# Cross-attention sums: the small keys' matmuls as 32 by 32 tiles, half of the channels shifted by one column group

### Which function is being tuned?

```python
q = (x @ Wq).reshape(B, N, HEADS, hd).transpose(0, 2, 1, 3)
k = (context @ Wk).reshape(B, M, HEADS, hd).transpose(0, 2, 1, 3)
v = (context @ Wv).reshape(B, M, HEADS, hd).transpose(0, 2, 1, 3)
scores = jnp.einsum('bhid,bhjd->bhij', q, k) * scale
scores = jnp.where(context_mask[:, None, None, :], scores, max_neg)
attn = jax.nn.softmax(scores, axis=-1)
out = jnp.einsum('bhij,bhjd->bhid', attn, v)
out = out.transpose(0, 2, 1, 3).reshape(B, N, DIM)
return out @ Wo
```

### What was edited?

The full matmul over chunk 0 becomes four tiles of 32 rows by 32 columns per half `g`. All column tiles of both halves come first, then all small tiles. The second half's channels go to column group `(j + 1) % 4`, so the result's partitions are shifted by 32 in that half, and `Wo`'s second half of rows is loaded with the same shift. The two halves of a sum lie in two PSUM banks (4 and 5 for the denominators, 6 and 7 for the values) instead of one, and the transposed second norm goes to bank 3. The small values (`V2`) and ones (`O2`) are kept compact: 64 and 32 elements per partition instead of 256 and 128.

```diff
-                vec.scalar_tensor_tensor(out=V2[par][:], in0=ps[:, 2, D:2 * D].rearrange("p (h i) -> p h i", h=H),
-                                         scalar=column(VALID2, b), in1=HM16[:, :, None].broadcast_to([P, H, HD]),
+                if only(b, 0):
+                    dve.wait_ge(g_c, 11)
+                vec.scalar_tensor_tensor(out=V2[par][:].rearrange("p g a i -> p (g a) i"), in0=ps[:, 2, D:D + 2 * 2 * HD].rearrange("p (q i) -> p q i", i=HD),
+                                         scalar=column(VALID2, b), in1=A4[:, :, None].broadcast_to([P, 4, HD]),
                                          op0=ALU.mult, op1=ALU.mult).then_inc(v_v2, 1)
...
-                vec.scalar_tensor_tensor(out=o2[:], in0=ps[:, 4, :], scalar=-1.0, in1=rden[:], op0=ALU.mult, op1=ALU.mult).then_inc(v_o2, 1)
+                vec.scalar_tensor_tensor(out=o2[:].rearrange("p (g n) -> p g n", g=2), in0=ps[:, 6:8, 0:N], scalar=-1.0,
+                                         in1=rden[:].rearrange("p (g n) -> p g n", g=2), op0=ALU.mult, op1=ALU.mult).then_inc(v_o2, 1)
...
-            for n, w in enumerate((wout, wq, wo)):
+            for n, w in enumerate((wout, wq)):
                 act.dma_start(wa[:, (3 + n) * KC * D:(4 + n) * KC * D].rearrange("p (k n) -> p k n", k=KC),
                               w.rearrange("(k p) n -> p k n", p=P)).then_inc(ld_w, 16)
+            act.dma_start(wa[:, 5 * KC * D:5 * KC * D + D], wo[0:P, :]).then_inc(ld_w, 16)
+            act.dma_start(wa[32:P, 5 * KC * D + D:6 * KC * D], wo[P:2 * P - 32, :]).then_inc(ld_w, 16)
+            act.dma_start(wa[0:32, 5 * KC * D + D:6 * KC * D], wo[2 * P - 32:2 * P, :]).then_inc(ld_w, 16)
...
-                sc.activation(rden[:], ps[:, 5, :], ACT.Ln).then_inc(a_ln, 1)
+                sc.activation(rden[:].rearrange("p (g n) -> p g n", g=2), ps[:, 4:6, 0:N], ACT.Ln).then_inc(a_ln, 1)
...
-                        last = te.matmul(ps[c, 2, D:2 * D].rearrange("p (g c) -> p g c", g=2)[:, :, c], ctxT[:, k, JA:JP + JB],
+                        last = te.matmul(ps[c, 2, D:D + 64].rearrange("p (g c) -> p g c", g=2), ctxT[:, k, JA:JP + JB],
                                          wv2[:, k, :].rearrange("p (g c) -> p g c", g=2)[:, :, c], start=(k == 0), stop=(k == 1))
...
+            def home(j, g):
+
+                c = (j + g) % NPAIR
+                return slice(32 * c, 32 * c + 32)
+
             def denominators(b, par):
 
                 pe.wait_ge(g_one, b + 1)
+                pe.wait_ge(a_e, exps_until(b, 0))
                 for g in range(2):
-                    o = slice(g * N, (g + 1) * N)
                     for j in range(NPAIR):
-                        if g == 0:
-                            pe.wait_ge(a_e, exps_until(b, max(2, 1 + j)))
-                        te.matmul(ps[32 * j:32 * j + 32, 5, o], O1[par][:].rearrange("p a i -> p (a i)"), expT[:, 1 + j, g, :],
+                        if g == 0 and j > 1:
+                            pe.wait_ge(a_e, exps_until(b, 1 + j))
+                        te.matmul(ps[home(j, g), 4 + g, 0:N], O1[par][:].rearrange("p a i -> p (a i)"), expT[:, 1 + j, g, :],
                                   start=True, stop=False)
-                    last = te.matmul(ps[:, 5, o], O2[par][:], expT[:, 0, g, :], start=False, stop=True)
+                for g in range(2):
+                    for j in range(NPAIR):
+                        last = te.matmul(ps[home(j, g), 4 + g, 0:N], O2[par][32 * j:32 * j + 32].rearrange("p a i -> p (a i)"),
+                                         expT[32 * j:32 * j + 32, 0, g, :], start=False, stop=True)
                 last.then_inc(p_den, 1)
 
             def weighted_values(b, par):
...
                 for g in range(2):
-                    o = slice(g * N, (g + 1) * N)
                     for j in range(NPAIR):
-                        te.matmul(ps[32 * j:32 * j + 32, 4, o], V1[par][:, g * NPAIR + j].rearrange("p a i -> p (a i)"),
+                        te.matmul(ps[home(j, g), 6 + g, 0:N], V1[par][:, g * NPAIR + j].rearrange("p a i -> p (a i)"),
                                   expT[:, 1 + j, g, :], start=True, stop=False)
-                    last = te.matmul(ps[:, 4, o], V2[par][:, g * HG:(g + 1) * HG].rearrange("p h i -> p (h i)"), expT[:, 0, g, :],
-                                     start=False, stop=True)
+                for g in range(2):
+                    for j in range(NPAIR):
+                        last = te.matmul(ps[home(j, g), 6 + g, 0:N], V2[par][32 * j:32 * j + 32, g].rearrange("p a i -> p (a i)"),
+                                         expT[32 * j:32 * j + 32, 0, g, :], start=False, stop=True)
                 last.then_inc(p_av, 1)
...
                 if s:
                     pe.wait_ge(v_xn[1], b + 2)
-                    transpose_tiles(6, xn2, p_xn[1])
+                    transpose_tiles(3, xn2, p_xn[1])
...
                     pe.wait_ge(a_xn[1], b + 2)
-                    ge(pe, v_o2, b + 1)
+                    ge(pe, v_rd, 2 * b + 2)
                     queries(4, 4, xn2T, v_xl[1], b + 2, p_q2)
```

More of the change, by code:

```diff
@@ L110, in attention_phase @@
         BM = sb("BM", [P, P], F32)
-        HM16 = sb("HM16", [P, H], F32)
+        A4 = sb("A4", [P, 4], F32)
         A2 = sb("A2", [P, 2], F32)
@@ L180, in attention_phase @@
         O1 = [sb(f"O1{i}", [P, 2, HD], F32) for i in range(2)]
-        V2 = [sb(f"V2{i}", [P, H, HD], F32) for i in range(2)]
-        O2 = [sb(f"O2{i}", [P, P], F32) for i in range(2)]
+        V2 = [sb(f"V2{i}", [P, 2, 2, HD], F32) for i in range(2)]
+        O2 = [sb(f"O2{i}", [P, 2, HD], F32) for i in range(2)]
         q2T = [sb(f"q2T{i}", [P, KC, N], F16) for i in range(2)]
@@ L396, in ones_columns @@
                                    column(VALID1, b).broadcast_to([P, 2 * HD]), ALU.mult)
-                pool.tensor_tensor(O2[par][:], BM[:], column(VALID2, b).broadcast_to([P, P]), ALU.mult).then_inc(g_one, 1)
+                pool.tensor_tensor(O2[par][:], A2[:, :, None].broadcast_to([P, 2, HD]), column(VALID2, b)[:, :, None].broadcast_to([P, 2, HD]),
+                                   ALU.mult).then_inc(g_one, 1)
             def picks(b, par):
@@ L422, in _ @@
             pool.tensor_copy(BM[:].rearrange("p (h i) -> p h i", h=HG), HM[:, :, None].broadcast_to([P, HG, HD]))
-            pool.tensor_copy(HM16[:].rearrange("p (g h) -> p g h", g=2), HM[:, None, :].broadcast_to([P, 2, HG]))
             pool.tensor_copy(A2[:], HM[:, 0:2]).then_inc(g_c, 1)
@@ L427, in _ @@
                 pool.tensor_tensor(A2[:], A2[:], HM[:, 2 * j:2 * j + 2], ALU.add).then_inc(g_c, 1)
+            gp.wait_ge(g_c, 10)
+            pool.tensor_copy(A4[:].rearrange("p (g a) -> p g a", g=2), A2[:, None, :].broadcast_to([P, 2, 2])).then_inc(g_c, 1)
             gp.wait_ge(a_mk, 2)
@@ L445, in score_constants @@
                                        pattern=[[-2, 2], [-1, 2], [0, JA]], channel_multiplier=1).then_inc(g_c, 1)
-                    gp.wait_ge(g_c, 11 + j)
-            gp.wait_ge(ld_w, 16 * 8)
+                    gp.wait_ge(g_c, 12 + j)
+            gp.wait_ge(ld_w, 16 * 10)
             def body(b, par, h):
@@ L655, in exact_quotient @@
                 ge(dve, a_o2T, b)
-                vec.tensor_tensor(o2[:], ps[:, 5, :], rden[:], ALU.mult).then_inc(v_rd, 1)
+                vec.tensor_tensor(o2[:].rearrange("p (g n) -> p g n", g=2), ps[:, 4:6, 0:N], rden[:].rearrange("p (g n) -> p g n", g=2),
+                                  ALU.mult).then_inc(v_rd, 1)
                 dve.wait_ge(v_rd, 2 * b + 1)
@@ L735, in body @@
                     dve.wait_ge(a_xn[1], b + 2)
-                    low(6, xn2T, NUP, v_xl[1])
+                    low(3, xn2T, NUP, v_xl[1])
                 if there(b - 1):
@@ L873, in body @@
                 if s:
-                    copy_xn(1, b + 1, 6, xn2T[0], NUP)
+                    copy_xn(1, b + 1, 3, xn2T[0], NUP)
                 if only(b, NB - 1):
@@ L891, in _ @@
             sc.activation(cols[:].rearrange("p w b -> p (w b)"), ps[:, 7, 0:5 * NB], ACT.Copy).then_inc(a_mk, 1)
-            act.wait_ge(ld_w, 16 * 8)
+            act.wait_ge(ld_w, 16 * 10)
             high_attention_weights(1)
@@ L1075, in body @@
                 if only(b, 0):
-                    pe.wait_ge(g_c, 14)
+                    pe.wait_ge(g_c, 15)
                 if t_:
```

### What does the profiler show before the change?

The page is one execution under the profiler, slowest core; times in us unless marked ns, Lnnn a source line. Parts: engine busy times, 40 slices in busy tenths (PEclk is TensorE's granted clock), DMA queues, the critical chain, the costliest instruction groups (busy, mean ns, idle before and its releaser), DMA issues. The chain is left out here.

```text
span 2491.4 us, 60018 instructions
## 1 busy us (share of the span) xinstructions
PE 2417.1 (97%) x20282; PEld 1537.7 (62%) x20282; DVE 2049.2 (82%) x3663; ACT 1294.7 (52%) x2063; POOL 814.9 (33%) x1339
## 2 busy tenths in 40 slices
PE   6999999999999999999999889999999899989999
PEld 4676666667766666777666544444444344448888
DVE  6888877888888788888878878888999999986665
ACT  4444444444444444444444457776888744443332
POOL 4444444444444444444444312222554500000000
PEclk9999999999999999999999989999999999999999
DMA  3111111111111111111111057776988799999996
GB/s 100 42 37 41 37 40 36 41 41 41 37 41 37 40 36 41 41 37 40 40 37 36 27 193 266 263 267 221 288 288 287 267 334 303 305 329 330 332 335 250
DMA packets 165020, 361.48 MB, mean 145 GB/s; under 512 B 17387, under 2 KB 57899, under 8 KB 164984
## 3 DMA queue, kind: packets, MB, share of 16 engines
q1 hardware_dynamic: 141128, 293.11, 35.7%
q10 hardware_dynamic: 23856, 67.91, 6.8%
HBM read 184.79 MB, written 176.16 MB: 145 GB/s over the span
## 5 line engine op out<-in xcount | busy, mean ns | idle before, releaser
L1784 PE MATMUL ps<-R,wh 128*128 (+1 forms) x2304 | 697.8, 381 | 7.6 <-DVE R L1477 4.2
L1784 PE MATMUL ps<-R,wl 128*128 (+1 forms) x1152 | 438.4, 381 | 0.0
L1784 PEld LDWEIGHTS ps<-R,wh 128*128 128x128 f16 x2304 | 226.1, 98 | 301.0 <-issue 20.9
L1859 PE MATMUL ps<-wh,R 128*128 128x256 f16 x1536 | 253.8, 274 | 3.7 <-DVE R L1639 3.7
L1859 PE MATMUL ps<-wl,R 128*128 128x256 f16 x768 | 210.4, 274 | 0.0
L796 ACT ACTIVATE expT<-ps 128x512 f32<-128x512 f32 x320 | 170.1, 607 | 63.7 <-PE ps L956 63.3
L595 DVE TENSOR_REDUCE mtile<-ps 128x16 bf16<-128x1280 f32 x128 | 191.0, 1492 | 11.5 <-PE ps L931 11.4
L358 POOL TENSOR_TENSOR ve<-mv,epst 128x2 f32<-128x2 f32 x192 | 38.4, 200 | 495.2 <-DVE mv L499 495.2
L1784 PEld LDWEIGHTS ps<-R,wl 128*128 128x128 f16 x1152 | 113.1, 98 | 129.6 <-issue 1.9
L1731 ACT ACTIVATE uq<-ps,sc 128x1024 int16<-128x1024 f32 x96 | 106.9, 1114 | 141.0 <-PE ps L1784 129.9
L1746 ACT ACTIVATE R<-R 128x1024 f16<-128x1024 int16 x96 | 94.4, 1046 | 155.4 <-PE ps L1859 145.9
(11 more groups left out here) (238 smaller groups left out, 5665.8 us busy)
## 6 DMA issues: line engine op xcount, KB each, us to landing
gate_scratch<-gs ACTq DMA_DIRECT2D x96, 512.0 KB, 3.0
product_scratch<-gs SPq DMA_DIRECT2D x96, 512.0 KB, 4.2
R<-product_scratch SPq DMA_DIRECT2D x96, 512.0 KB, 6.3
gf<-gate_scratch SPq DMA_DIRECT2D x48, 512.0 KB, 4.6
gs<-gate_scratch SPq DMA_DIRECT2D x48, 512.0 KB, 4.7
level_scratch<-gz SPq DMA_DIRECT2D x96, 256.0 KB, 3.2
xf<-level_scratch SPq DMA_DIRECT2D x96, 256.0 KB, 3.4
xin<-in_x SPq DMA_DIRECT2D x64, 256.0 KB, 2.6
```

The costliest lines, as they stand in the source:

```text
L1784: last = te.matmul(o, lhs[:, w, col:col + P], tokens(n, k, part), start=(k == 0 and q == 0), stop=(k == KC - 1 and q == 2))
L1859: last = te.matmul(o, lhs[par][:, c0:c0 + P], rhs[:, 2, w0:w0 + D], start=(k == 0 and q == 0), stop=(k == FT - 1 and q == 2))
```

### How fast was the old version?

| | before |
|---|---|
| time, median of 3 runs | 2492.46 us (2492.31 to 2492.47) |
| profiled execution, its own time | 2493.15 us |
| profiled execution, span | 2491.4 us |
| TensorE matmul (PE) busy | 2417.1 us, 97% |
| TensorE weight load (PEld) busy | 1537.7 us, 62% |
| VectorE (DVE) busy | 2049.2 us, 82% |
| ScalarE (ACT) busy | 1294.7 us, 52% |
| GpSimd (POOL) busy | 814.9 us, 33% |

### What did the forecast say?

The prediction took TensorE to bound the loop. Its sums would save likeliest 1.4 us per batch, of which 1.05 us was kept after VectorE's waits: 64 x 1.05 = 67 us less, 2425 us, range 2385 to 2468.

### Did it help?

The edit saved 3.4% of the run time.

The changed kernel takes 2406.02 us (median of 4 runs, 2405.35 to 2411.05), the kernel before on the same chip 2492.39 us. The ratio is 0.966, with a 95% interval of 0.9644 to 0.9677: 86.4 us less.

The account below looks back on a forecast made before the run.

Parts of the forecast that it names:

- TensorE sets the pace: In the loop over 64 batches TensorE bounds the time, busy 199.06 of 200 us, VectorE 160.63.
- Half of the switches of tiling go: In the four sums of a batch, tiles in a row halve the switches; column tiles of two sums take 0.57 + 0.45 us.
- Eight small tiles run abreast: In each block of two sums, eight small tiles take 0.45 us if eight run abreast, 0.88 us if four.
- The strongest way to the other side: Small tiles run in turn: eight take 3.5 us instead of 1.26, 4.5 us more per batch, 2780 us; slower had chance 0.12.
- two abreast: Milder case of small tiles not running fully abreast: the kernel would still take some 2530 us; no chance of its own.
- what VectorE takes back: VectorE's chain from first residual to second queries gets less room, TensorE begins to wait; 1.05 of 1.4 us per batch kept.
- The compact small values: On VectorE the small values fall from 468 ns to perhaps 220 ns, giving back a quarter of a microsecond.

### Why was the prediction right, and which term it mis-sized?

The main cause of the measured outcome: TensorE's block of four cross-attention sums, which lies on the path that sets a turn, fell from 4.70 to 3.18 us per batch, 0.67 us of it by putting tiles of a kind together and the rest by small tiles on eight places of their own. The turn (one pass of the loop, a batch) fell by 1.43 us, from 21.72 to 20.29 us, and the kernel by 86.4 us, to 2406.02 us; the forecast was 2425 us in a range of 2385 to 2468 us.

- **TensorE sets the pace.** This was argued from its 199 busy us in 200 at full clock. It held: of 1.52 us saved in its block 1.43 us reached the turn.
- **Half of the switches of tiling go.** Nearly so: counted in the timelines, the switches into, within and out of the block fell from 8 to 5, not 4, as the block now ends in small tiles ahead of a full matmul. With full matmuls kept and only the order in blocks changed, the block took 4.03 us and the kernel 2451.82 us: 40.6 of the 86.4 us. A lone group of four column tiles, with a switch of tiling behind it, takes 0.57 us, and two groups together 1.00 us, so the second adds 0.43 us; the 0.14 us between them is what a switch adds there. The Trainium skill, "TensorEngine Tiling (Array Packing)", section "Key Properties", states that a change of tiling mode drains the engine; the trace agrees, with that 0.14 us.
- **Eight small tiles run abreast.** The forecast left open eight or four abreast, 0.45 to 0.88 us. It was eight: 0.59 us, with a switch of 0.14 us in it that the 0.45 us had left out. It was the shift of the second half's channels by one column group that did it. Without the shift the same eight tiles, two on each place, took 1.00 us and the kernel 2450.40 us, 44.4 us more, the same as with full matmuls. The Trainium skill, "TensorE: Matmul & The Clock Gate", section "Part 3: Packing small matmuls — row/col tiling", states that tiles at different row and column positions work at the same time; the 0.59 against 1.00 us agrees.
- **The strongest way to the other side** was that small tiles run one by one. No run showed that: even four alone took 0.56 us, against 0.63 us of the full matmul they replace. But with the four of each half put right behind their column tiles, and so neither in blocks nor eight abreast, the kernel took 2482.71 us, only 9.7 us less than before. Small tiles as such bring little. (For two abreast the forecast said some 2530 us; its own terms, 4 x 0.44 us instead of 1.26 us in each of two sums, give about 2555 us.)
- **The step that was mis-sized** was what VectorE takes back. The forecast kept 1.05 of 1.4 us per batch, a loss of 0.35 us; measured was a loss of 0.09 us of 1.52 us, 0.07 us of it a short wait of TensorE for the low part (the fp16 remainder that VectorE makes) of the second norm. Of the 0.38 us per batch between 1.05 and 1.43 us, 0.26 us are this term and 0.12 us the block. Over 64 batches that is 24 us. But 64 x 1.43 us are 91.5 us, 5 us more than came, as the first and last turns saved less; so the time came out 19 us below the forecast. The mechanism was named rightly, and it is near: with the wide small values put back alone, TensorE's block stayed at 3.18 us and the loss was 0.24 us (a turn of 20.44 us), the kernel 2415.51 us.
- **The compact small values** were forecast to fall from 468 to about 220 ns and to give back a quarter of a microsecond. They fell to 267 ns, 0.20 us, and gave 0.15 us per turn. By the timelines they did it by another way than VectorE's own row of steps, where a longer wait for GpSimd took the 0.20 us up again: ScalarE's copy of the large values waits for the small ones, and the denominators' logarithm and exponential, on which VectorE's quotient hangs, stand behind that copy. In the kernel before, ScalarE still waited 0.47 us for TensorE's denominators behind that copy. No run moved the copy by itself, so this path is read and not tested.

### What carries over to other kernels?

Count what a block of small matmuls costs in groups: one stream's length for each group that must share columns or places (0.43 us here), and a further piece for each switch of tiling (0.14 us here). In this kernel small tiles paid when they sat on places that no other tile of the block used and when tiles of a kind stood together: the order alone, with full matmuls, brought 40.6 of 86.4 us, the tiles on their own places without the order 9.7 us. When the bounding engine gets shorter, look at which engine's row of steps it then meets, and at what a freed slot in that row was filling.

### What was unexpected of the hardware and the schedule?

Eight small fp32 tiles on four places (32 by 32 parts of the array) took as long (1.00 us) as two full matmuls (1.06 us), although each holds a sixteenth of the array: behind a first one, 256 columns took 0.43 to 0.44 us on a place as on the whole array. And moving 0.7 us of VectorE's statistics behind a step for which TensorE waited made the kernel with the wide small values slower, 2434.61 against 2415.51 us, because it opened a gap of 0.30 us that nothing filled and delayed the next step for which TensorE waits by 0.40 us.
